# A mixture-of-experts phase with its second weights loaded during attention, and expert look-ups of four tiles between the main products of a pair

### What is the reference?

```python
# x: (32,3,224,224), txt: (32,77,192)
h = tok(x)                                   # shifted patches, layernorm, projection to 192
h = concatenate([h, txt], axis=1)            # 32 x 273 x 192
h = h + attn(layernorm(h), ...)              # attention over 32 rows, 8 heads of 96, and a 768-wide ReLU block
h = h + ffn(layernorm(h), ...)

def ffn(x):                                  # D = 192, I = 96, E = 8 experts, 2 picked per row
    w, idx = gate(x, gate_w, gate_b)
    combine = einsum('tk,tke->te', w, one_hot(idx, E))
    h1 = einsum('td,edh->teh', x, W1) + B1
    h3 = einsum('td,edh->teh', x, W3) + B3
    g = swiglu(h1 * h3)
    per_expert = einsum('tei,eid->ted', g, W2) + B2
    return einsum('ted,te->td', per_expert, combine) + shared_ffn(x, ...)
```

### What does the change do?

The second weights get a place behind the first weights, over buffers of attention, and are loaded there by SyncE, those of experts 0 to 5 in attention's last step and those of 6 and 7 two steps later, when the buffers are free; only the 192 columns that are used are stored in DRAM and moved. The table is turned by a TensorE transpose, so that a slot's tiles lie side by side in one row, and a look-up reads four tiles at once, for SyncE (row numbers) and for TensorE (columns). TensorE's look-up for the next two pairs stands between the main products of the two tiles of every second pair, instead of behind those of each pair. The wait for the second weights at the head of the expert phase goes; the end of attention waits for their loads.

```diff
@@ place_counts
-    p.tab, p.pad_row = sb("m_tab", [128, 2 * NSLOT], I32), sb("m_pad_row", [128, SE], I32)
+    p.tab, p.pad_row = sb("m_tab", [2 * NSLOT, 128], I32), sb("m_pad_row", [128, SE], I32)
...
+    p.w2e = p.at("m_w2e", [INNER + 1, ECOL], F32, 4 * ECOL)
@@ attention, SyncE
                     load_experts(3)
+                    load_second(slice(0, 6))
...
+                if i == STEPS + 1:
+                    sp.wait_ge(xw_done, 7)
+                    load_second(slice(6, EXPERTS))
...
+            def load_second(e):
+                for p in (slice(0, INNER), slice(INNER, INNER + 1)):
+                    sp.dma_start(places.w2e[p, :].rearrange("p (e c) -> p e c", e=EXPERTS)[:, e, 0:D],
+                                 T["w2e"][p, e, :]).then_inc(w2_in, 16)
...
+            sp.wait_ge(w2_in, 64)
@@ attention, TensorE
             program(pe, step, first)
+            pe.wait_ge(tab_steps, TAB_STEPS)
+            pe.transpose(lg[0:2 * NSLOT, 0, 0:128], off[:, :], ident[:, :]).then_inc(tab_turned, 1)
@@ attention, VectorE: table
-                link(dve.tensor_scalar(off[:, NSLOT:], off[:, NSLOT:], float(EXPERTS - 1), 384.0, ALU.min, ALU.mult))
-                dve.tensor_tensor(places.tab[:, 0:NSLOT], off[:, 0:NSLOT], places.row_of, ALU.add)
-                link(dve.tensor_copy(places.tab[:, NSLOT:], off[:, NSLOT:]))
-                dve.sem_inc(tab_done, 1)
+                dve.tensor_scalar(off[:, NSLOT:], off[:, NSLOT:], float(EXPERTS - 1), 384.0, ALU.min, ALU.mult)
+                link(dve.tensor_tensor(off[:, 0:NSLOT], off[:, 0:NSLOT], places.row_of, ALU.add))
+                assert chain.k == TAB_STEPS
+                dve.wait_ge(tab_turned, 1)
+                dve.tensor_copy(places.tab[:, :], lg[0:2 * NSLOT, 0, 0:128]).then_inc(tab_done, 1)
@@ experts, SyncE
-                i, slot = n % NT, n // NT
-                row = sp.value_load(tab[i:i + 1, slot:slot + 1], min_val=0, max_val=NSLOT * SLOT_ROWS - 128)
-                sp.dma_start(pl[:, n % PL, :], pay[bass.ds(row, 128), :]).then_inc(pl_in[q % RING], 16)
+                if n % GROUP == 0:
+                    _, rows = nc.values_load_multi_w_load_instructions(
+                        tab[n // NT:n // NT + 1, n % NT:n % NT + GROUP], engines=[mybir.EngineType.SP], min_val=0,
+                        max_val=NSLOT * SLOT_ROWS - 128)
+                sp.dma_start(pl[:, n % PL, :], pay[bass.ds(rows[n % GROUP], 128), :]).then_inc(pl_in[q % RING], 16)
@@ experts, TensorE
-                for n in (2 * q, 2 * q + 1):
-                    i, slot = n % NT, n // NT
-                    columns[n] = pe.value_load(tab[i:i + 1, NSLOT + slot:NSLOT + slot + 1])
+                n = 2 * q
+                if n % GROUP == 0:
+                    at = NSLOT + n // NT
+                    _, values = nc.values_load_multi_w_load_instructions(tab[at:at + 1, n % NT:n % NT + GROUP],
+                                                                         engines=[mybir.EngineType.PE], min_val=0, max_val=384 * (EXPERTS - 1),
+                                                                         skip_runtime_bounds_check_because="clamped in the table")
+                    for k, value in enumerate(values):
+                        columns[n + k] = value
...
                 for t in range(2):
+                    if t == 1 and q + 1 < NP:
+                        look_up(q + 1)
                     c = bass.ds(columns[2 * q + t], 384)
...
-            pe.wait_ge(w2_in, 16)
             pe.wait_ge(ready, 2)
...
                 if q < NP:
                     e_mains(q)
-                if q + 1 < NP:
-                    look_up(q + 1)
                 if q + 2 < NP:
@@ experts, ScalarE
-            act.dma_start(w2e[:, :], T["w2e"]).then_inc(w2_in, 16)
```

More of the change, by code:

```diff
@@ L147, in place_counts @@
     turned = nc.sbuf_base
+    assert turned == early + 4 * (3 * QKV + 3 * HEADS * RELW + 2 * HEADS * ROWS)
+    p.w2e = p.at("m_w2e", [INNER + 1, ECOL], F32, 4 * ECOL)
     p.turned = sb("m_turned", [128, 4 * ROWS])
@@ L461, in attention_phase @@
     PITCH = HEADS * REL + SEQ
+    TAB_STEPS = 10
     rel_d = nc.dram_tensor("rel_d", (4 * TILES * SEQ * (PITCH - 1) + PITCH,), F32, kind="Internal").ap()
@@ L548, in attention_phase @@
         pool_set_up, nm_done = sem("a_pool_set_up"), sem("a_nm_done")
-        tab_done, pad_out, static_out, xhi_done, xw_done, tab_steps = [sem("m_" + n) for n in (
-            "tab_done pad_out static_out xhi_done xw_done tab_steps").split()]
+        tab_done, pad_out, tab_turned, xhi_done, xw_done, tab_steps, w2_in = [sem("m_" + n) for n in (
+            "tab_done pad_out tab_turned xhi_done xw_done tab_steps w2_in").split()]
         we_in = [sem(f"m_we_in{k}") for k in range(4)]
@@ L644, in _ @@
             sp.wait_ge(scat, 16 * NSLOT * TILES * STEPS)
-            sp.wait_ge(static_out, 48)
-            sp.wait_ge(pad_out, 16 * SE)
+            sp.wait_ge(pad_out, 16 * (SE + 1 + NSLOT))
+            sp.wait_ge(w2_in, 64)
         @block.tensor
@@ L953, in step @@
                 if i == 4:
-                    act.dma_start(out[ROUTED:, :], T["pads"][:, 0:D]).then_inc(static_out, 16)
+                    act.dma_start(out[ROUTED:, :], T["pads"][:, 0:D]).then_inc(pad_out, 16)
                     for slot in range(NSLOT):
                         at = slot * SLOT_ROWS + EXPERTS * REGION
-                        act.dma_start(pay[at:at + EXPERTS * 128, :], T["pads"][EXPERTS * 128:, :]).then_inc(static_out, 16)
+                        act.dma_start(pay[at:at + EXPERTS * 128, :], T["pads"][EXPERTS * 128:, :]).then_inc(pad_out, 16)
                 if front:
@@ L1322, in table @@
             def table():
-                link = Steps(dve, tab_steps).link
+                chain = Steps(dve, tab_steps)
+                link = chain.link
                 dve.wait_ge(rank_free, STEPS)
@@ L1492, in expert_phase @@
     PL = 2 * RING
+    GROUP = 4
+    assert NT % GROUP == 0
     with ExitStack() as ctx:
@@ L1495, in expert_phase @@
         we_hi, we_lo, we_low, we_tail = places.we_hi, places.we_lo, places.we_low, places.we_tail
-        w2e = sb("m_w2e", [97, ECOL])
-        ident, tab = places.ident, places.tab
+        w2e, ident, tab = places.w2e, places.ident, places.tab
         pl = sb("m_pl", [128, PL, PW])
@@ L1507, in expert_phase @@
         EZ, EM, EG, EY = 0, 2, 6, 7
-        (w2_in, ready, zt_done, zhi_done, zlo_done, main_done, h1_done, e_prod,
+        (ready, zt_done, zhi_done, zlo_done, main_done, h1_done, e_prod,
          xg_done, sg_done, g_done, gt_done, gts_done, y_done, e_ys, dve_steps) = [sem("m_" + n) for n in (
-            "w2_in ready zt_done zhi_done zlo_done main_done h1_done e_prod "
+            "ready zt_done zhi_done zlo_done main_done h1_done e_prod "
             "xg_done sg_done g_done gt_done gts_done y_done e_ys dve_steps").split()]
@@ L1786, in layouts @@
     w2e = np.concatenate([F["W2"], F["B2"][:, None]], 1)
-    L["w2e"] = np.pad(w2e, ((0, 0), (0, 0), (0, 384 - D))).transpose(1, 0, 2).reshape(INNER + 1, -1)
+    L["w2e"] = w2e.transpose(1, 0, 2)
     p = np.arange(128)
```

### What did one profiled run look like?

How to read it: one execution, slowest core, us unless ns; L and a number is a source line. 1 busy time by engine, 2 the same in 40 slices (tenths; PEclk the granted TensorE clock), 3 DMA queues, 4 the chain that set the end, 5 groups by cost and what they waited for, 6 DMA issues and landing times. The chain is left out here.

```text
span 1897.7 us, 36580 instructions
## 1 busy us (share of the span) xinstructions
PE 1688.6 (89%) x11985; PEld 1575.3 (83%) x11985; DVE 1247.4 (66%) x3748; ACT 939.1 (49%) x1912; POOL 677.6 (36%) x664
## 2 busy tenths in 40 slices
PE   7999589999999999999999999999986118988996
PEld 5999589999999999999999999999986016666664
DVE  5677266767777777777777777777777305555553
ACT  1335345555555555556555555555544005555553
POOL 0235212133323222223332322222332206777776
PEclk9999799999999999999999999999997559999998
DMA  7764221242222222222222222222232315766765
GB/s 270 251 218 152 68 70 39 57 140 64 72 68 68 56 59 71 74 71 65 64 71 68 68 57 58 71 74 71 59 92 73 118 38 84 111 109 109 117 111 67
DMA packets 199118, 171.67 MB, mean 90 GB/s; under 512 B 88375, under 2 KB 186137, under 8 KB 198169
## 3 DMA queue, kind: packets, MB, share of 16 engines
q1 hardware_dynamic: 160856, 125.23, 24.2%
q0 software_dynamic: 28512, 33.33, 10.1%
q10 hardware_dynamic: 9570, 10.78, 1.7%
HBM read 92.92 MB, written 70.52 MB: 86 GB/s over the span
## 5 line engine op out<-in xcount | busy, mean ns | idle before, releaser
L1646 POOL DMA_INDIRECT out<-m_ys,m_pl x152 | 236.9, 1558 | 159.2 <-ACT m_ys L1632 129.8
L900 ACT ACTIVATE qk<-fr 128x384 f32<-128x384 f32 x276 | 135.1, 492 | 143.2 <-PE fr L700 138.7
L1067 POOL DMA_INDIRECT m_pay<-pz,idx x138 | 136.8, 991 | 142.3 <-issue 138.8
L1046 POOL TENSOR_TENSOR rstd<-ve,mhalf 128x3 f32<-128x3 f32 x46 | 41.3, 898 | 392.0 <-DVE ve L1128 392.0
L411 PE MATMUL acc<-wk,xb 128*128 128x194 f32 x784 | 146.0, 342 | 8.7 <-DMA xb<-in_xw 7.6
L750 PE MATMUL bk<-wo,o_hi 96*128 96x384 f32 x483 | 143.5, 360 | 0.0
L411 PEld LDWEIGHTS acc<-wk,xb 128*128 128x128 f32 x784 | 133.9, 197 | 9.5 <-DMA xb<-in_xw 7.8
L1370 DVE SCALAR_TENSOR_TENSOR logit<-lg,pos 32x256 f32<-32x256 f32 x276 | 115.8, 420 | 39.3 <-DMA pos<-rel_d 24.1
L1535 PE MATMUL m_pm<-ident,m_pl 128*128 128x128 f32 x304 | 48.8, 285 | 102.2 <-DMA m_w2e<-in_w2e 71.7
L737 PEld LDWEIGHTS bk<-bd,v 128*96 128x96 f32 x1104 | 129.7, 165 | 12.1 <-DVE bd L1159 6.3
L737 PE MATMUL bk<-bd,v 128*96 128x128 f32 x1104 | 134.0, 275 | 6.1 <-DVE bd L1159 6.0
(11 more groups left out here) (299 smaller groups left out, 4970.1 us busy)
## 6 DMA issues: line engine op xcount, KB each, us to landing
xb<-in_xw SPq DMA_DIRECT2D x49, 512.0 KB, 4.6
m_pl<-m_pay SPq DMA_DIRECT2D x152, 130.0 KB
rel_d<-relp SPq DMA_DIRECT2D x69, 252.0 KB
qk<-qk SPq DMA_DIRECT2D x276, 48.0 KB, 1.8
pos<-rel_d SPq DMA_DIRECT2D x69, 128.0 KB, 4.7
h<-hs SPq DMA_DIRECT2D x23, 288.0 KB, 3.6
hres<-hs SPq DMA_DIRECT2D x23, 288.0 KB, 3.1
out<-hres SPq DMA_DIRECT2D x23, 288.0 KB, 2.9
```

What stands on the lines that cost most here:

```text
L900: act.activation(out, inp, func, **kw).then_inc(front_free, 1)
L1067: pool.indirect_dma_start(pay[:, :], bass.IndirectOffsetOnAxis(ap=idx[:, t, slot:slot + 1], axis=0), pz[:, u, t, :], None).then_inc(scat, 16)
L1646: pool.indirect_dma_start(out[:, :], bass.IndirectOffsetOnAxis(ap=pl[:, n % PL, IDX:IDX + 1].bitcast(U32), axis=0), ys[:, n % YS, :], None ...
```

### How fast was the old version?

| what | value |
|---|---|
| time, median of 3 runs | 1899.27 us (1899.06 to 1900.12) |
| the profiled execution: its own time, and its span | 1899.87 us, 1897.7 us |
| TensorE matmul busy | 1688.6 us (89%) |
| VectorE, ScalarE, GpSimd busy | 1247.4, 939.1, 677.6 us |
| expert phase, from its first load to the end of the span | 1503.94 to 1897.7 us |
| landing of a 128 KB transfer of the attention phase (`pos<-rel_d`), median | 4.7 us |

### What was predicted before the run?

The prediction took the wait for the second weights to hold the expert phase's start and TensorE to pace the steady stretch, with GpSimd limiting the gain: 1899.3 - 46 + 1.5 - 27 = 1828 us, between 1811 and 1848.

### Faster or slower?

Faster: a run takes 4.0% less time than it did.

| | before | after |
|---|---|---|
| time, median | 1899.16 us (1896.51 to 1900.12, 4 runs) | 1823.01 us (1821.67 to 1826.33, 4 runs) |
| ratio | | 0.9604, 95% interval 0.9587 to 0.9621 |
| span of the profiled execution | 1897.7 us | 1820.1 us |
| fetch of the first tile issued | 1504.68 us | 1501.47 us |
| first transpose of the expert phase | 1556.96 us | 1504.20 us |

The change is faster by 76 us. The spans differ by 77.6 us, in three parts: the phase begins 3.2 us earlier; the wait from the first fetch to the first transpose falls from 52.3 to 2.7 us (49.6); the rest of the phase is 24.8 us shorter.

What follows compares the result with a forecast made beforehand.

Steps and rivals of the forecast that it cites:

- The wait for the second weights goes, 46 us: Start of expert phase: with weights already there, TensorE's first transpose comes at about 1511 instead of 1556.96 us, saving 46 us.
- The strongest rival: Expert phase: tiles' own fetch keeps the start near 1557, look-up inside main products stalls longer; about 1905 us; slower given 0.02.
- The transposed table costs 1.5 us: Ahead of the padding writes: one more hand-over to TensorE and back costs about 1.5 us, by estimate.
- A delay of attention by its last loads: End of attention: its last loads may be delayed by a microsecond.
- TensorE stands 0.43 us a pair because of the look-up of two registers: Steady stretch, behind main products: one four-tile load in two pairs costs half or less, saving 0.3 to 0.4 us a pair.
- The place between the two tiles doesn't hide the look-up by itself: Steady stretch: the sequencer must wait for the look-up wherever it stands, so its place alone hides nothing; no size given.
- GpSimd limits the gain, and a pair of 3.8 us fits: Steady stretch: GpSimd's adds, 3.12 us plus 0.34 us of issue, take 3.46 us a pair, so 3.8 us still fits.
- The steady part in sum, 27 us: Steady stretch of the expert phase: 0.3 to 0.4 us less a pair gives 27 us over 76 pairs.

### Why the prediction came out, and where one of its steps failed

The change took 76 us off (1899.2 to 1823.0 us, ratio 0.9604, 0.9587 to 0.9621); 1828 us had been forecast. The main cause is the wait at the head of the expert phase: from the first tile's fetch to TensorE's first transpose it was 52.3 us before and is 2.7 us after.

- **The wait for the second weights goes, 46 us.** Right, and a little more: 49.6 us. What the forecast did not see is why that load took 53 us. It was one transfer of 97 rows, and it ran on one of the 16 DMA engines: in its last 13 us the DMA share was 0.06 and the rate 26 GB/s. With that load left at the head of the phase and only cut into 96 rows and 1 row, the share was 0.96 (with the tiles' fetches beside it), the first transpose came at 1508.33 us, and the kernel took 1854.2 us, 43 us less than before. So most of what moving the weights into attention gave was to be had without moving them (the change cuts them into 96 rows and 1 row as well); being there early is worth the remaining 6 us (first fetch to first transpose 8.3 us with the load cut, 2.7 us after the change). The strongest rival, that the tiles' own fetch would hold the start near 1557 us, did not come: the first transpose began at 1504.20 us.
- **The transposed table costs 1.5 us.** Too much, and the 1.5 us was an estimate with no row behind it: from the table's first operation to the first padding write it was 4.12 us before (1486.21 to 1490.33) and is 4.55 us after (1482.32 to 1486.87), 0.43 us more. A delay of attention by its last loads does not show. The phase began 3.2 us earlier, but that is not the change's doing: 2.6 us of it were there at 1326 us already (GpSimd's operation of 1329.05 us before came at 1326.43), ahead of the loads of the weights at 1395 and 1473 us, and with the load only cut in two, where attention is as before, the phase began 4.6 us earlier.
- **TensorE stands 0.43 us a pair because of the look-up of two registers; one load for four tiles should cost half as much, 0.3 to 0.4 us a pair less.** This step failed: it took the loads for the whole cause and put the declared bounds, which the change also brings, at nothing. With half of GpSimd's adds left out, so that TensorE sets the pace, one load in two pairs takes 1816.3 us with the checks (3.8 us a pair) and 1784.9 us without (3.40 us): the checks cost 31 us, 0.4 us a pair. Without the checks two loads a pair take 1784.3 us, the same. With the checks the loads do count: the 4.17 us a pair of the kernel before, with two loads, are about 0.36 us more than the 3.8 us, which is the size that had been forecast, though those two kernels differ in more than the loads. So the standing came from loads and checks together, and without the checks nothing of it is left: an undisturbed pair fell from 4.17 to 3.33 us, by 0.84 us, not by 0.3 to 0.4.
- **The place between the two tiles doesn't hide the look-up by itself.** The place is indeed worth nothing that was measured: with the look-up of four tiles behind the main products the kernel took 1826.3 us (0.9625, 0.9601 to 0.9648, against 0.9604), and with half the adds 1784.9 us in place of 1785.8 us. But not for the reason given, that the sequencer has to wait wherever it stands: with the checks gone nothing stands at either place. With the checks kept, only the place behind the products was tried.
- **GpSimd limits the gain, and a pair of 3.8 us fits.** Right in kind, but GpSimd's own time was put too low, at 3.46 us a pair. That took 0.34 us of issue a pair from the trace before, where part of the issue is hidden in the waits for ScalarE; after the change it is 0.56 us (22.9 us over 41 pairs). GpSimd is then busy or at issue for 152.6 of 160 us, 3.72 us a pair, and a pair takes 3.9 us. With half the adds left out the kernel took 1785.8 us and 3.40 us a pair, so the adds hold back another 37 us.
- **The steady part in sum, 27 us.** Measured 24.8 us (340.7 to 315.9 us from the first transpose to the end). That the size came out is luck: TensorE gained twice what was expected, and GpSimd's adds took more than half of that back.

Left open: with all the adds in place neither the declared bounds nor the number of loads was tried by itself. With the checks and one load in two pairs TensorE needs 3.8 us a pair, and GpSimd's adds hold the changed kernel at 3.9, so how much of the 24.8 us each of them earned there is not known. SyncE's look-up was grouped as well, and this was not tried by itself; before, TensorE waited for a fetched tile only once in the steady stretch, for 0.4 us, so it set no pace there. GpSimd's own time and the landing of its adds were not told apart.

### What carries over to other kernels?

When a wait ends with a transfer, look at the DMA share while it runs: 0.06 is one engine of 16, and 97 rows (a bias row behind 96) can be cut into 96 and 1 before anything is moved; here that alone was worth 43 us. And ask which engine is next: here GpSimd's own time was 3.72 us of the 4.17 us that a pair took, so it had only some 0.45 us to spare, and it took back more than half of what TensorE gained.

### What did the runs show of the hardware that was not expected?

A load of four registers costs TensorE's queue 0.33 us, one register 0.31 us, and without run-time checks neither shows in the time (1784.9 and 1784.3 us). A check of 18 ns before each main product, with register operations of up to 151 ns ahead of some, does show: 0.4 us a pair. With the checks there, a load shows too: 0.38 us from the last product to the transpose with one, 0.19 us without.

TensorE's waits for tiles cost it clock too. After the longest of them in the changed kernel, timeline and stretches (the last three numbers are the granted clock, the DMA share and GB/s):

```profile
1678.53 1.09 PE L1554 MATMUL m_pm<-ident,m_pl 128*128 128x128 f32 x4 [4.01 <-DMA m_pl<-m_pay]
```

```profile
1678.00:1682.00 4.00, 3.47 (x13) 3.48 (x14) 1.37 (x4) 1.51 (x4) 3.39 (x3) 0.50 0.77 126
1682.00:1686.00 4.00, 4.00 (x21) 3.96 (x21) 0.93 (x3) 0.65 (x3) 3.39 (x3) 0.73 0.68 110
```

After standing for 4.0 us its four transposes took 1.09 us in place of 0.60 to 0.63, with a granted clock of 0.50 (1.2 in place of 2.4 GHz), which rose again within the four microseconds from 1682. Before, and with half the adds, the clock of the steady stretch was 1.00 (1600 to 1760 us); after it was 0.96.
